# Two of a fused layer's seven weight folds moved from the attention stage to the block before it

**Profiler page.** The page is one execution under the profiler, slowest core; times in us unless marked ns, Lnnn a source line. Parts: engine busy times, 40 slices in busy tenths (PEclk is TensorE's granted clock), DMA queues, the critical chain, the costliest instruction groups (busy, mean ns, idle before and its releaser), DMA issues.

```text
span 1295.6 us, 30567 instructions
## 1 busy us (share of the span) xinstructions
PE 1237.8 (96%) x11725; PEld 551.5 (43%) x11725; DVE 767.5 (59%) x1825; ACT 1109.9 (86%) x1263; POOL 407.2 (31%) x1397
## 2 busy tenths in 40 slices
PE   8997999999999999999999999999999999999866
PEld 6554544334434443444433443333433334333355
DVE  6774226674656665667566564565553565664576
ACT  4664999999999999998999999999998999999533
POOL 3321225342342234223433233222431224231153
PEclk9998999999999999999999999999999999999979
DMA  5984453332432233222333132232332223220000
GB/s 172 313 305 169 138 150 100 121 123 85 131 91 87 70 113 105 88 87 86 100 100 102 53 99 87 71 102 67 113 105 70 66 70 99 70 66 6 22 1 17
DMA packets 68050, 130.14 MB, mean 100 GB/s; under 512 B 14502, under 2 KB 29884, under 8 KB 67900
## 3 DMA queue, kind: packets, MB, share of 16 engines
q1 hardware_dynamic: 63612, 123.88, 30.8%
q10 hardware_dynamic: 4288, 4.26, 1.1%
HBM read 102.94 MB, written 20.97 MB: 96 GB/s over the span
## 4 chain that ended last, share of the span: by engine, by line
PE 69%; DVE 9%; ACT 6%; issue 4%; POOL 2%; DMA 0%; ACTq 0%; DVEq 0%
PE O L1387 31%; PE S L1371 20%; PE F L209 15%; ACT probs L1314 6%; DVE feed_mem L1579 2%; DVE feed_mem L1580 2%; PE F L1437 1%; PE S L1456 1%; DVE stC L1478 1%; DVE feed_mem L1512 1%; DVE tmpC L1496 1%; DVE feed_mem L1569 1%; DVE feed_mem L1578 0%; DVE rstdC L1497 0%; PE S L1454 0%
## 5 line engine op out<-in xcount | busy, mean ns | idle before, releaser
L1314 ACT ACTIVATE probs<-S 128x1024 f32<-128x1024 f32 x1056 | 999.7, 1029 | 78.2 <-PE S L1371 56.6
L1387 PE MATMUL O<-probs,vg 128*32 128x512 f32 (+3 forms) x4608 | 523.9, 564 | 1.4 <-DVE o_turned L1531 1.4
L1371 PE MATMUL S<-q_op,k_op 64*128 64x512 f32 (+3 forms) x2304 | 374.2, 420 | 24.2 <-ACT probs L1314 16.0
L1371 PEld LDWEIGHTS S<-q_op,k_op 64*128 64x128 f32 x2304 | 184.7, 185 | 286.4 <-ACT probs L1314 194.9
L1387 PEld LDWEIGHTS O<-probs,vg 128*32 128x32 f32 x4608 | 117.4, 109 | 203.4 <-issue 190.4
L1266 POOL TENSOR_SCALAR tmpC<-mvC 128x2 f32<-128x2 f32 x84 | 19.8, 235 | 471.3 <-DVE rstdC L1488 470.2
L1293 POOL TENSOR_SCALAR_AFFINE_SELECT probs<-probs 128x512 f32<-128x512 f32 (+1 forms) x160 | 98.7, 624 | 176.1 <-ACT probs L1314 175.7
L1512 DVE TENSOR_SCALAR feed_mem<-feed_mem,rstdC,nmrC 128x256 f32<-128x256 f32 x168 | 77.1, 500 | 120.3 <-POOL nmrC L1277 116.3
L1563 DVE TENSOR_TENSOR feed_mem<-F,bffn 128x512 f32<-128x512 f32 x56 | 38.5, 688 | 139.8 <-PE F L209 139.7
L209 PE MATMUL F<-wfT,feed_mem 128*32 128x256 f32 x1792 | 118.0, 380 | 0.5 <-DVE feed_mem L1582 0.4
L1579 DVE SCALAR_TENSOR_TENSOR feed_mem<-feed_mem 128x512 f32<-128x512 f32 x126 | 102.3, 812 | 7.9 <-DVE feed_mem L1569 4.7
(11 more groups left out here) (174 smaller groups left out, 1073.0 us busy)
## 6 DMA issues: line engine op xcount, KB each, us to landing
k_op<-qk_rows SPq DMA_DIRECT2D x256, 256.0 KB, 3.6
qk_rows<-parts SPq DMA_DIRECT2D x32, 512.0 KB, 4.7
q_op<-qk_rows SPq DMA_DIRECT2D x128, 128.0 KB, 3.0
k_op<-qk_rows SPq DMA_DIRECT2D x48, 128.0 KB, 2.6
x_in<-in_L_attn_x ACTq DMA_DIRECT2D x8, 512.0 KB, 5.2
feed_mem<-in_L_attn_x SPq DMA_DIRECT2D x16, 256.0 KB, 2.9
attT<-o_div SPq DMA_DIRECT2D x126, 32.0 KB, 2.2
out<-feed_mem SPq DMA_DIRECT2D x14, 256.0 KB, 2.4
```

What stands on the lines that cost most here:

```text
L1314: nc.scalar.activation(probs[:, n % NP, :, :], S[:, n % NS, :, :], ACT.Exp, scale=SCALE).then_inc(exp_ok, 1)
L1371: last = nc.tensor.matmul(S[:, n % NS, a, at:at + TT - q0], k_op[mine, c % RING, pair, k0:k0 + P], q_op[mine, v % QS, pair, q0:TT], start= ...
L1387: last = nc.tensor.matmul(O[h * STRIP:(h + 1) * STRIP, q0:TT], vg[:, kb, col:col + STRIP], probs[:, n % NP, a, at:at + TT - q0], start=fir ...
```

**Timings so far.**

- median of 3 runs (lowest, highest): 1297.34 us (1296.79, 1297.77)
- profiled execution's span: 1295.6 us
- TensorE (PE) busy: 1237.8 us, 96%
- ScalarE (ACT) busy: 1109.9 us, 86%
- VectorE (DVE) busy: 767.5 us, 59%
- GpSimd (POOL) busy: 407.2 us, 31%
- chain that ended last, by engine: PE 69%, DVE 9%, ACT 6%
- chain, largest lines: O L1387 31%, S L1371 20%, F L209 15%

**Computes.**

```python
h = layernorm(x)
qkv = h @ w_attn.T + b_attn + 0.5 * (h @ la_attn.T @ lb_attn.T)
att = softmax(causal(q @ k.T / sqrt(16))) @ v            # 16 heads, T = 4096
x = x + layernorm(att @ w_proj.T + b_proj + 0.5 * (att @ la_proj.T @ lb_proj.T))
h = layernorm(x)
for blk in range(3):                                     # w[i]: dequantised, 256 x 256
    y = h @ w[2*blk].T + bias[2*blk] + (h @ la[2*blk].T) @ lb[2*blk].T
    y = gelu(layernorm(y) * gamma[blk] + beta[blk])
    h = h + y @ w[2*blk+1].T + bias[2*blk+1] + (y @ la[2*blk+1].T) @ lb[2*blk+1].T
x = x + layernorm(h)
```

**Patch.** Folds 0 and 1 (the output projection and the first feed-forward matrix) are done at the head of the guard's block, ahead of TensorE's load of the flag, in whole products and not in strips. They go to banks F and O, which are now allocated before the guard; the guard's own scores take six banks and not eight. At the head of the last block VectorE copies both out. `plan()` has five folds left, the first of them due when the first one was.

```diff
 def guard(nc, g, d):
-    SPAN = 4 * TT
+    SPAN = 3 * TT
+    SPANS = -(-T // SPAN)
...
             @block.tensor
             def _(pe):
+                for j in range(FOLDED_EARLY):
+                    for n in range(NC):
+                        last = fold(nc, g, (3 + j) * NC + n, g["early_ps"][j][:, n * C:(n + 1) * C], nc.tensor.matmul)
+                    last.then_inc(g["folded"], 1)
                 need = pe.value_load(g["need_max"][0:1, 0:1], min_val=0, max_val=1)
                 with pe.If(need == 1):
...
+FOLDED_EARLY = 2
...
 def plan():
-    feed = [("fold", j, 0, n) for j in range(FOLDS) for n in range(NC)]
-    due = {x: FOLD_FROM + FOLD_EACH * x[1] for x in feed}
+    feed = [("fold", j, 0, n) for j in range(FOLDED_EARLY, FOLDS) for n in range(NC)]
+    due = {x: FOLD_FROM + FOLD_EACH * (x[1] - FOLDED_EARLY) for x in feed}
...
-    for j in range(FOLDS):
+    for j in range(FOLDED_EARLY, FOLDS):
         item(("evac_fold", j, 0), "DVE", 0.8, [("fold", j, 0, NC - 1)], 1)
...
 def attend_and_feed(nc, g, d):
-        O = ctx.enter_context(nc.psum_tensor("O", [P, TT], F32))
-        F = ctx.enter_context(nc.psum_tensor("F", [P, TT], F32))
+        F, O = g["early_ps"]
+        early_out = sem("early_out")
...
+                    if b == 0:
+                        pe.wait_ge(early_out, FOLDED_EARLY)     # weigh
...
                         if name == "fold":
-                            pass
+                            if t == FOLDED_EARLY:
+                                pe.wait_ge(early_out, 1)
...
+                for j, into in enumerate((g["wpT"], g["wfT"][:, 0])):
+                    dve.wait_ge(g["folded"], j + 1)
+                    nc.vector.tensor_copy(into[:, :, :].rearrange("p c o -> p (c o)"), g["early_ps"][j][:, :]).then_inc(early_out, 1)
+                dve.wait_ge(early_out, FOLDED_EARLY)
                 link(0, nc.vector.memset(o_turned[:, :, :], 0.0))
```

More of the change, by code:

```diff
@@ L618, in guard @@
         unseen = sb("unseen", [P, P], BF16)
-        mx = sb("mx", [P, 2, HG * QB], F32)
+        mx = sb("mx", [P, SPANS, HG * QB], F32)
         top = sb("top", [P, HG * QB], F32)
@@ L697, in _ @@
                     dve.sem_inc(reduced, 2)
-                    nc.vector.memset(mx[:, 1, :], 3.0 * NEG).then_inc(chain, 1)
+                    nc.vector.memset(mx[:, 1:, :], 3.0 * NEG).then_inc(chain, 1)
                     dve.wait_ge(chain, 1)
@@ L706, in _ @@
                         dve.wait_ge(reduced, i * STEPS + HG * NCH + 2)
-                        nc.vector.tensor_tensor(top[:, :], mx[:, 0, :], mx[:, 1, :], ALU.max).then_inc(tops_ok, 1)
+                        nc.vector.reduce_max(top[:, :], mx[:, :, :].rearrange("p s q -> p q s"), AX.X).then_inc(tops_ok, 1)
                         dve.wait_ge(scored, i * STEPS + STEPS)
@@ L951, in plan @@
         elif name == "fold":
-            found = [(name, t - 1, k, NC - 1)] if t else []
+            found = [(name, t - 1, k, NC - 1)] if t > FOLDED_EARLY else []
         elif name != "project":
@@ L1631, in build @@
             project(nc, g, d)
+        g["folded"] = ctx.enter_context(nc.semaphore("folded"))
+        g["early_ps"] = [ctx.enter_context(nc.psum_tensor(n, [P, TT], F32)) for n in ("F", "O")]
         guard(nc, g, d)
```

**Outcome.** About level: a run takes 0.45% less time than it did.

| | before | after |
|---|---|---|
| median (lowest, highest), 5 runs each | 1296.95 us (1296.63, 1297.77) | 1292.21 us (1291.14, 1292.78) |
| ratio, 95% interval | | 0.9955 [0.9944, 0.9966] |
| profiled execution's span | 1295.6 us | 1289.6 us |

By the medians the kernel is 4.7 us faster. The page of the kernel after: span, busy time, the chain by engine and by line, and the two largest products.

What follows compares the result with a forecast made beforehand. The prediction took TensorE to set the pace from 119 us to the end of attention, and to idle before it. Work -3.6, clock -1.9 and delay +2.0 gave -3.5 us, so 1293.8 us, range 1289.0 to 1298.5.

Steps and rivals of the forecast that it cites:

- 3.6 of work: Attention stage: two of seven folds, about 1.78 us each at full clock, leave it, saving 3.6 us.
- 1.9 of clock: Start of attention: with a shorter pause before the first score, most of a 2.3 us half-clock loss goes; 1.9 us counted.
- 2.0 of delay: Before the first score: flag load, guard's closing barrier and first score come behind the folds, 2 us of their 3.5 us.
- Matrix work taken out of that stage shortens it one for one: Attention stage, from 119 us: TensorE hardly rests (16.00 us busy of 16.00), so removed matrix work shortens it equally.
- The static order may move some us: Attention stage: its order is planned anew, which may move some us either way; no size given.
- The strongest way to the other side: Folds at half clock, 6.7 us ahead of the flag's load, new order 2 us worse: 1301 us; slower by over 0.2%: 0.13.

**Why the prediction held, and where it did not.**

The main cause is the one forecast: about 3.6 us of TensorE work left the attention stage for a stretch in which TensorE had idled 6.5 us, and the first score came only about 1 us later for it. With the two folds gone altogether and the new order the kernel took 1292.9 us, 3.8 us less than before. With the folds done early but all seven still done later it took 1296.0 us, 0.7 us less. The two parts add to 4.5 us; the change measured 4.7. With the folds whole and the order planned for five, but the folds at the head of the last block, it took 1297.2 us against 1296.7 before, so width and order together bring nothing while the work stays in the stage.

The forecast was 3.5 us, as 3.6 of work plus 1.9 of clock less 2.0 of delay. By the traces the terms were 3.56, 2.35 and 0.98, together 4.9 us. So it came out about 1.2 us short of the measured 4.7: the delay was put 1.0 us too high and the clock 0.45 too low. Below, "first score" is TensorE's first product of attention, and the "transpose of O" is VectorE's of the bank with the weighed values, done 32 times in every kernel and so a milestone.

- **The delay was mis-sized**: 2.0 us put down, 0.98 us measured (0.55 us where the folds were done early and once more later; why it is less there is not shown). The folds took 3.75 us, where 3.5 were put down, and kept TensorE busy until 117.55 us; the first score came 2.4 us later. In the kernel before, 5.2 us passed between the moment at which they could have begun (113.9 us) and the first score. With one fold moved only 0.13 us of delay was left. So by these figures 2.8 of those 5.2 us, spent on the flag's load, the jump over the guard's body and the barrier, ran under the queued products.
- **The clock**: 1.9 us counted. In the profiled execution it was 2.35 us: a granted clock of 1.00 from the first score on, where 0.50 to 0.55 stood before. But this is not safe. With the same folds in the same place and the old order behind them the clock fell in the first scores, after 2.0 us of rest, and 1.6 us were lost; with one fold moved it fell after 3.2 us of rest. In timed runs of the former the clock's gain less the delay is 0.7 us by the medians (ratio 0.9996, an interval that holds 1), where the prediction's terms gave none (1.9 - 2.0). The five timed executions of the changed kernel have mean granted clocks of 0.990 to 0.992 (the profiled one 0.991), and the six of the kernel with the two folds gone 0.986 to 0.989, so the gain in clock is not that of one execution alone (these means take in every fall of the clock, later ones too).

  The Trainium skill, "TensorE: Matmul & The Clock Gate", Part 1, says that half rate is the idle state, that activity lifts it, and that the number of slow products varies from run to run of one kernel. The traces agree with the first two: seven of the eight kernels had a low clock at this place, for 1.6 to 3.7 us of loss, and it rose to 1.00 in each while TensorE worked; the eighth, the changed kernel, lost nothing. For the third, the twelve executions of the kernel with the folds done early and once more later go from 1294.3 us at a mean granted clock of 0.991 to 1300.7 us at 0.985.
- **"Matrix work taken out of that stage shortens it one for one"** is the step that failed as a rule. It held in size here, 3.56 us (two folds of 1.78) beside 2.35 of clock in a stretch that shrank by 5.95 us from the first score to the 31st transpose of O. But with the two folds' products left out and every engine's order kept, the kernel gained 1.8 us, and with one left out nothing. The folds had filled TensorE's time while ScalarE worked through the first exponentials. With two left out TensorE waited (its waits for ScalarE up to the 23rd transpose were 6.7 us, and 5.9 before), and in the profiled executions the clock stayed low for longer.

  With the clock's losses taken off, the same stretch shrank by about 2.5 us there, and by 4.0 us with the two folds gone and the order planned anew (1043.47 - 2.35 us before, 1038.73 - 1.58 then). So by these single traces about 1.5 of the 2.0 us between the two kernels is the order; the rest is left to the clock, and is not measured apart, as the profiled execution with two left out was the slowest of its twelve (1298.6 us, median 1295.6). Planned anew, the third fold moved into the gap. That TensorE was busy for 16.00 us of 16.00 had not shown what ScalarE needed of that time.

  The Trainium skill, "Perfetto Trace Analysis", section "Identifying the Most-Contended Engine", says that TensorE's busy share by products is no good measure of how close it is to its roofline, as pipelined products look smaller in the trace. This case has no measure of that roofline; what it shows is that the busy time did not tell the gain: between the first score and the 31st transpose it fell by 4.3 us and the stretch by 5.95.
- **"The static order may move some us"**: it did, in favour. With one fold early and an order planned for six the kernel gained 2.8 us, 1.0 more than the fold's work. From the first score to the 31st transpose it gained 3.9 us, of which work is 1.8 and the clock 0.7; the other 1.4 us are the order's, with 1.5 us fewer waits. Why the second fold then brings only 1.7 us by the medians, and what offsets in the kernel after the 1.6 us of waits that it too has lost, was not tested.

The strongest way to the other side, both folds at half clock ahead of the flag, did not come: TensorE had rested 1.3 us when they began, and they ran at a clock of 1.00.

**What to carry to other kernels.**

Work of the engine that sets the pace, moved into a stretch where it waits for flags and barriers, costs there only what sticks out: 1.0 us of 3.8 here. Put it ahead of the wait, not behind. And plan the static order anew after taking work out: the same two folds were worth 3.8 us with a new order and 1.8 us in the old one (about 4.0 and 2.5 with the clock's losses taken off), even on an engine that the profile calls 96% busy.

**What the runs showed of the hardware.**

- The clock fell to half after rests that differed much. After the projection's last product, at 112.1 to 112.6 us, it fell between 114.9 and 117.0 us in the five kernels that did nothing then. After the early folds it fell 3.2 us behind a single one; of the two kernels with both folds early it did not fall in one, in 2.4 us of rest, and fell in the other behind 2.0 us of rest, when the scores had already run for 0.6 us.
- Where TensorE had waits in its first microseconds (one fold or two left out in the old order) the low clock lasted 6.9 and 7.9 us from the first product, one execution each; where it had none, 3.2 to 4.7 us.
- A wait of 1.5 us in the middle of attention, with one of 0.4 us behind it, was enough in some executions: the clock fell about a microsecond after TensorE had resumed, for 1.5 to 1.7 us of loss. It is seen in the profiles of five of the six other kernels run here, in one of them also at 243 us, and in neither the profile before nor after, which have the same waits. This moves single executions by as much as the effects measured here, and so the medians and the milestones count and not the spans. In all eight profiles the clock also fell once between 968 and 974 us, so that loss is common to them.
